# An LSTM with residual: inputs laid out by the host for one transfer a chunk, and sums of weight blocks moved to GpSimd

## The edit

The host hands over the arrays in the order in which the tiles want them: x once by rows (for the residual) and once with its columns on the partitions, h0 turned, Wx and Wh by chunk, the bias by tile. The four transfers of each load, one for each group of 32 partitions, become one; the bias keeps four. The turns of x and h0 on VectorE fall away, and the tile of turned x becomes a double buffer, loaded directly. ScalarE issues the bias ahead of the first x. T1, T2 and T3 are made on GpSimd, before its first maximum over the partitions. The output is written in the order of the tiles and put back by the host.

```diff
-            for ch in chunks:
-                for j in tiles:
-                    engine.dma_start(raw[L * j:L * j + L, ch], view[ch, j]).then_inc(loaded[ch], 16)
+            for ch in chunks:
+                engine.dma_start(raw[:, ch], given[ch]).then_inc(loaded[ch], 16)
...
             def load_x(n, r):
-                for j in range(NJ):
-                    sp.dma_start(x_in[L * j:L * j + B, r], x_view[j, :, bass.ds(n * TB, TB), :]).then_inc(x_loaded[r], 16)
+                sp.dma_start(x_T[:, r].rearrange("p ch t b -> p (ch t b)"), x_cols[n]).then_inc(x_loaded[r], 16)
...
             for j in range(NJ):
-                sc.dma_start(x_in[L * j:L * j + B, 0], x_view[j, :, 0:TB, :]).then_inc(x_loaded[0], 16)
-            for j in range(NJ):
-                sc.dma_start(bias_bc[L * j:L * j + B].rearrange("p (g c) -> p g c", g=4),
-                             bias_view[j].partition_broadcast(B)).then_inc(bias_loaded, 16)
+                sc.dma_start(bias_bc[L * j:L * j + B], bias_view[j].partition_broadcast(B)).then_inc(bias_loaded, 16)
+            sc.dma_start(x_T[:, 0].rearrange("p ch t b -> p (ch t b)"), x_cols[0]).then_inc(x_loaded[0], 16)
...
@@ vector, prepare
-                turn_x(0, 0, 1)
                 v.wait_ge(bias_loaded, 16 * NJ)
...
-                make_t1(0)
-                make_t3(0)
                 scale_of_rows(0)
-                make_t2(0)
                 cut_wx_lo(0, "B11", "B21")
                 make_t4(0)
-                make_t1(1)
                 cut_wx_lo(0, "T1", "T2", "T3")
-                make_t3(1)
                 scale_of_rows(1)
                 largest_weight(0)
-                make_t2(1)
...
-                nc.vector.transpose(h_T[:, :, :], h0_in[:, :].rearrange("p (ch l) -> p ch l", ch=NCH)).then_inc(h_turned, 1)
                 weight_scale(0)
-                turn_x(1, 1, 1)
...
@@ vector, block
-                        if within(n + 3, NB):
-                            turn_x(n + 3, 1 - r, i + 2 + r)
...
@@ gpsimd
+            def make_t1(cp):
+                pool.wait_ge(wx_loaded[cp], 16)
+                nc.gpsimd.tensor_tensor(t1[:, cp], w_block(0, 1)[:, cp], w_block(0, 0)[:, cp], ALU.subtract).then_inc(t1_made, 1)
+
+            def make_t3(cp):
+                pool.wait_ge(wx_loaded[2 + cp], 16)
+                nc.gpsimd.tensor_tensor(t3[:, cp], w_block(1, 1)[:, cp], w_block(0, 1)[:, cp], ALU.subtract).then_inc(t3_made, 1)
+
+            def make_t2(cp):
+
+                pool.wait_ge(raw_done, WX_NTH[cp])
+                pool.wait_ge(wx_summed, WX_NTH[cp])
+                pool.wait_ge(t1_made, cp + 1)
+                pool.wait_ge(t3_made, cp + 1)
+                nc.gpsimd.tensor_tensor(w_block(0, 1)[:, cp], t3[:, cp], w_block(0, 0)[:, cp], ALU.add).then_inc(t2_made, 1)
+
+            for cp in range(2):
+                make_t1(cp)
+                make_t3(cp)
+                make_t2(cp)
             share_xmax(0, 0)
```

More of the change, by code:

```diff
@@ L13, with lstm_residual @@
 AX = mybir.AxisListType
[L16 to L35, removed]
+def lstm_residual(nc, x_rows, x_cols, h0_cols, Wx, Wh, bias, out):
+    NB, P, TB, C = x_rows.shape
+    NCH, _, G = Wx.shape
+    NJ = 4
     L = 32
+    B = P // NJ
+    T = NB * TB
     ZW = 4 * C
     HW = ZW // 2
-    TB = P // B
-    NB = T // TB
     NQ = T // 2
@@ L73, in lstm_residual @@
         bias_d = sb("bias_d", [P, HW])
-        x_in = sb("x_in", [P, 2, TB, C])
         x_abs = sb("x_abs", [P, TB * C], F16)
-        x_T = sb("x_T", [P, NCH, TB, B])
+        x_T = sb("x_T", [P, 2, NCH, TB, B])
         forms = sb("forms", [P, 2, 16, 2 * B])
-        x0_T = forms[:, 1, 8:16].rearrange("p (ch t) s -> p ch (t s)", ch=NCH).rearrange("p ch (t b) -> p ch t b", b=B)
         x_hi = sb("x_hi", [P, 2, 8, 2 * B], F16)
@@ L86, in lstm_residual @@
         y = sb("y", [P, 2, TB, C])
-        h0_in = sb("h0_in", [P, C])
         h_T = sb("h_T", [P, NCH, B])
@@ L115, in lstm_residual @@
         scale_add = sb("scale_add", [P, 5], I32)
-        xmax = sb("xmax", [P, 1])
+        xmax = sb("xmax", [P, 2])
         xmax_all = sb("xmax_all", [P, 2])
@@ L157, in lstm_residual @@
         tables_done = sem("tables_done")
-        h_turned = sem("h_turned")
         zeros_set = sem("zeros_set")
@@ L172, in lstm_residual @@
         z_unscale_set = sem("z_unscale_set")
-        x_turned = sem("x_turned")
         x_scaled = sem("x_scaled")
@@ L211, in lstm_residual @@
         y_done = sem("y_done")
[L213 to L218, removed]
+        bias_view = bias.rearrange("(j w) -> j w", j=NJ)
         HC = C // 2
@@ L278, in taken, with load_weights, flat @@
             return (not isinstance(q, int) or q >= FIRST_PAIR) and within(q, NQ)
-        def load_weights(engine, raw, view, loaded, chunks, tiles):
+        def load_weights(engine, raw, given, loaded, chunks):
             for ch in chunks:
-                for j in tiles:
-                    engine.dma_start(raw[L * j:L * j + L, ch], view[ch, j]).then_inc(loaded[ch], 16)
-        TURNS = (0, 2, 1, 3)
+                engine.dma_start(raw[:, ch], given[ch]).then_inc(loaded[ch], 16)
+        def flat(block):
+            return block.rearrange("p t c -> p (t c)")
         def started(value):
@@ L312, in load_x @@
             def load_x(n, r):
-                for j in range(NJ):
-                    sp.dma_start(x_in[L * j:L * j + B, r], x_view[j, :, bass.ds(n * TB, TB), :]).then_inc(x_loaded[r], 16)
+                sp.dma_start(x_T[:, r].rearrange("p ch t b -> p (ch t b)"), x_cols[n]).then_inc(x_loaded[r], 16)
             def load_res(n, r):
-                for j in range(NJ):
[L318 to L323, removed]
+                sp.dma_start(flat(x_res[:, r]), flat(x_rows[n])).then_inc(res_loaded[r], 16)
+            load_weights(sp, wx_raw, Wx, wx_loaded, WX_ARRIVE)
+            sp.dma_start(h_T[:, :, :].rearrange("p ch b -> p (ch b)"), h0_cols).then_inc(h0_loaded, 16)
             load_x(1, 1)
-            load_weights(sp, wh_raw, wh_view, wh_loaded, range(NCH), TURNS)
+            load_weights(sp, wh_raw, Wh, wh_loaded, range(NCH))
             load_res(0, 0)
[L327 to L331, removed]
+            sp.wait_ge(raw_done, NCH)
+            sp.wait_ge(xmax_done, 1)
+            load_x(2, 0)
+            sp.wait_ge(x_scaled, 2)
+            load_x(3, 1)
             def block(i, n, r):
[L334 to L337, removed]
+                if within(n + 4, NB):
+                    sp.wait_ge(x_scaled, 2 * (n + 2))
+                    load_x(n + 4, r)
                 if within(n + 1, NB):
@@ L344, in block @@
                     sp.wait_ge(y_done, T - 1)
-                    for j in range(NJ):
-                        sp.dma_start(out_view[j, :, T - TB:T - 1, :], y[L * j:L * j + B, r, 0:TB - 1]).then_inc(y_stored[r], 16)
+                    sp.dma_start(flat(out[n, :, 0:TB - 1]), flat(y[:, r, 0:TB - 1])).then_inc(y_stored[r], 16)
                     sp.wait_ge(y_done, T)
-                    for j in range(NJ // 2):
-                        sp.dma_start(out_view[j, :, T - 1, :], y[L * j:L * j + B, r, TB - 1]).then_inc(y_stored[r], 16)
+                    sp.dma_start(out[n, 0:P // 2, TB - 1], y[0:P // 2, r, TB - 1]).then_inc(y_stored[r], 16)
                 else:
                     sp.wait_ge(y_done, n * TB + TB)
-                    for j in range(NJ):
-                        sp.dma_start(out_view[j, :, bass.ds(n * TB, TB), :], y[L * j:L * j + B, r]).then_inc(y_stored[r], 16)
+                    sp.dma_start(flat(out[n]), flat(y[:, r])).then_inc(y_stored[r], 16)
             run_blocks(sp, block)
-            sp.wait_ge(y_stored[0], 16 * NJ * (NB // 2))
-            sp.wait_ge(y_stored[1], 16 * NJ * (NB // 2 + 1))
+            sp.wait_ge(y_stored[0], 16 * (NB // 2))
+            sp.wait_ge(y_stored[1], 16 * (NB // 2 + 2))
         @block_ctx.tensor
@@ L374, in _ @@
             pe.wait_ge(bias_placed, TB)
-            pe.wait_ge(x_turned, 1)
+            pe.wait_ge(x_loaded[0], 16)
             for ch in WX_ARRIVE:
-                pe.wait_ge(wx_loaded[ch], 16 * NJ)
+                pe.wait_ge(wx_loaded[ch], 16)
                 raw = by_tile(wx_raw[:, ch])
@@ L380, in _ @@
                     for j in range(NJ):
-                        mm = add(Z[s][L * j:L * j + B, :], x0_T[:, ch, s, :], raw[:, j])
+                        mm = add(Z[s][L * j:L * j + B, :], x_T[:, 0, ch, s, :], raw[:, j])
                 mm.then_inc(raw_done, 1)
-            pe.wait_ge(h_turned, 1)
+            pe.wait_ge(h0_loaded, 16)
             for ch in range(NCH):
-                pe.wait_ge(wh_loaded[ch], 16 * NJ)
+                pe.wait_ge(wh_loaded[ch], 16)
                 raw = by_tile(wh_raw[:, ch])
@@ L474, in sum_of_x @@
             def sum_of_x(n, r, count):
[L476 to L481, removed]
+                sc.wait_ge(x_loaded[r], 16 * count)
+                if started(n - 1):
+                    sc.wait_ge(xmax_shared, n - 1)
```

(46 more changed lines are left out.)

## The computation

```python
# x (32, 512, 512), h0 (32, 512), Wx and Wh (512, 2048), b (2048), all float32
xW = jnp.einsum('ntd,dg->ntg', x, Wx) + b
def step(carry, xw_t):
    prev_h, prev_c = carry
    a = xw_t + prev_h @ Wh
    i = jax.nn.sigmoid(a[:, :Hd])
    f = jax.nn.sigmoid(a[:, Hd:2 * Hd])
    o = jax.nn.sigmoid(a[:, 2 * Hd:3 * Hd])
    g = jnp.tanh(a[:, 3 * Hd:])
    next_c = f * prev_c + i * g
    next_h = o * jnp.tanh(next_c)
    return ((next_h, next_c), next_h)
(_, _), hs = jax.lax.scan(step, (h0, c0), jnp.swapaxes(xW, 0, 1))
return x + jnp.swapaxes(hs, 0, 1)
```

## Where the time went without the edit

| what | value |
|---|---|
| median of three runs | 2572.73 us (2572.11 to 2573.49) |
| the profiled execution's own time | 2572.24 us |
| its span in the trace | 2570.4 us |
| TensorE (PE) busy | 2515.8 us, 98% |
| VectorE (DVE) busy | 2117.0 us, 82% |
| ScalarE (ACT) busy | 1566.8 us, 61% |
| GpSimd (POOL) busy | 47.9 us, 2% |
| chain that ended last | PE 97%, DVE 1%, ACT 1%, DMA 1% |

### One profiled run, no edit

One profiled execution on the slowest core, in us unless ns is written; L12 is line 12 of the kernel. 1 busy time (PEld: TensorE's weight loads), 2 busy tenths in 40 slices (PEclk: granted clock), 3 DMA queues, 4 the chain that ended last, 5 costly groups with the idle time before them and its releaser, 6 DMA issues.

```text
span 2570.4 us, 166404 instructions
## 1 busy us (share of the span) xinstructions
PE 2515.8 (98%) x67392; PEld 1806.9 (70%) x67392; DVE 2117.0 (82%) x8740; ACT 1566.8 (61%) x5915; POOL 47.9 (2%) x134
## 2 busy tenths in 40 slices
PE   3899999999999999999999999999999999999998
PEld 0677777777777777777777777777777777777775
DVE  5888888888888888888888888888888888888887
ACT  6666666666666666666666666666666666666664
POOL 0000000000000000000000000000000000000000
PEclk7999999999999999999999999999999999999999
DMA  7111111111111111111111111111111111111111
GB/s 157 39 41 37 39 46 37 37 45 41 37 40 45 37 37 46 40 37 42 44 37 37 47 39 37 43 42 37 38 47 38 37 45 41 37 39 46 37 37 27
DMA packets 223581, 109.84 MB, mean 43 GB/s; under 512 B 25280, under 2 KB 222528, under 8 KB 222528
## 3 DMA queue, kind: packets, MB, share of 16 engines
q1 hardware_dynamic: 222304, 108.92, 16.9%
q10 hardware_dynamic: 1248, 0.56, 0.1%
HBM read 75.83 MB, written 33.55 MB: 43 GB/s over the span
## 4 chain that ended last, share of the span: by engine, by line
PE 97%; DVE 1%; ACT 1%; DMA 1%; issue 0%; ACTq 0%; DVEq 0%
PE Z L363 71%; PE run L363 19%; PE extra L363 6%; DMA bias_bc<-in_bias 1%; ACT wh_lo L587 0%; ACT wx_hi L575 0%; DVE wx_lo L809 0%; DVE wh_lo L814 0%; ACT Z L566 0%; ACT wh_hi L578 0%; ACTq L556 0%; DVE h_hi L881 0%; ACT act L542 0%; ACTq L558 0%; DVE gc L898 0%
## 5 line engine op out<-in xcount | busy, mean ns | idle before, releaser
L363 PE MATMUL Z<-wh_hi,hT_hi 128*32 128x512 f16 x8176 | 796.8, 379 | 4.7 <-DVE hT_hi L886 4.0
L363 PE MATMUL Z<-wh_lo,hT_hi 128*32 128x512 f16 x8176 | 796.7, 379 | 0.0
L542 ACT ACTIVATE act<-Z 128x128 f32<-128x128 f32 x1024 | 287.6, 281 | 570.2 <-PE Z L363 570.2
L363 PE MATMUL Z<-wh_hi,hT_lo 128*32 128x512 f16 x8176 | 529.9, 379 | 0.0
L553 ACT ACTIVATE tanh_c<-gc 128x64 f32<-128x64 f32 x1024 | 262.8, 257 | 308.2 <-DVE gc L907 249.1
L363 PE MATMUL run<-wx_hi,x_hi 128*32 128x256 f16 x6096 | 431.5, 273 | 14.8 <-DVE x_lo L706 14.8
L363 PE MATMUL run<-wx_lo,x_hi 128*32 128x256 f16 x6096 | 431.6, 273 | 0.0
L363 PE MATMUL run<-wx_hi,x_lo 128*32 128x256 f16 x6096 | 431.6, 273 | 0.0
L363 PE MATMUL Z<-wx_lo,x_hi 128*32 128x256 f16 x6096 | 431.2, 273 | 0.0
L363 PE MATMUL Z<-wx_hi,x_hi 128*32 128x256 f16 x6096 | 431.2, 273 | 0.0
L363 PE MATMUL Z<-wx_hi,x_lo 128*32 128x256 f16 x6096 | 431.2, 273 | 0.0
(11 more groups left out here) (95 smaller groups left out, 4048.2 us busy)
## 6 DMA issues: line engine op xcount, KB each, us to landing
x_res<-in_x SPq DMA_DIRECT2D x512, 64.0 KB, 2.1
x_in<-in_x SPq DMA_DIRECT2D x508, 64.0 KB, 2.1
out_y<-y SPq DMA_DIRECT2D x508, 64.0 KB, 1.7
wx_raw<-in_Wx SPq DMA_DIRECT2D x16, 256.0 KB, 10.3
wh_raw<-in_Wh SPq DMA_DIRECT2D x16, 256.0 KB, 16.9
x_in<-in_x ACTq DMA_DIRECT2D x4, 64.0 KB, 5.7
bias_bc<-in_bias ACTq DMA_DIRECT2D x4, 64.0 KB, 13.9
out_y<-y SPq DMA_DIRECT2D x4, 48.0 KB, 1.6
```

The source lines that it names most:

```text
L363: return nc.tensor.matmul(out, lhsT, rhs, start=False, stop=last, skip_group_check=True)
L542: nc.scalar.activation(half_gates(act, a)[:, 0:2], half_gates(Z[s], a)[:, 0:2], ACT.Sigmoid, scale=scale).then_inc(gates_done, 1)
```

## Measured

Change in run time: -0.27%.

The changed kernel takes 2565.89 us (median of 11 runs, 2565.02 to 2566.36), 6.84 us less than the 2572.73 us of the kernel before: a ratio of 0.9973 with a 95% interval of 0.9964 to 0.9982. The profiled execution took 2565.98 us, with a span of 2564.2 us. It is faster and inside the forecast range, but the gain is about half of the 12.8 us forecast.

What follows compares the result with a forecast made beforehand. From 70 us on the matrix products on TensorE were taken to set the pace, so only the start could move: 2572.7 - 12.5 (earlier start) - 0.3 (store at the end) = about 2560 us, range 2555 to 2567.

Steps and rivals of the forecast that it cites:

- the sums on GpSimd would cost nothing up to 4 us each: At the start, T1, T2 and T3 on GpSimd: up to 4 us a sum costs nothing; one estimated at 2.4 us.
- an early start, capped at 12.5 us by the weights: Start: ScalarE's chain could begin some 14 us earlier; last Wh chunk, landing near 43 us, limits the gain to 12.5 us.
- nothing for the blocks: Blocks, from 70 us on: the turn of x that VectorE loses is slack beside full TensorE, so no gain is counted.
- 0.3 us for the store at the end: End of the kernel: storing the output in fewer transfers gives perhaps 0.3 us.
- The forecast of a loss: Start: six GpSimd sums of 8 us each finish near 59 us, 11 past 47.74, giving 2584 us; chance of slower 0.06.

## Looking back

### Why the prediction was right in direction and range, and twice too large

**The main cause.** The change does two things that pull against each other in the first 70 us. The new layout alone, with the sums left on VectorE, took 2560.54 us, 12.6 us less than the 2573.14 us of the kernel before beside that run; the sums on GpSimd alone, with the old layout, took 2578.11 us, 5.0 us more; both together 2565.89 us. The layout wins because the bias and the first x go in four times larger pieces: with those two alone sent as before, in pieces of 512 bytes, the bias landed at 22.58 us in place of 10.42 and the kernel took 2576.97 us.

**The step that failed: that the sums on GpSimd would cost nothing up to 4 us each.** The prediction asked only whether each sum would be ready for its readers. That part was judged well: a sum took 2.33 us undisturbed, 3.37 us at most, and none came too late for the cut that needs it. What was left out is their price on VectorE. While a sum of GpSimd runs, VectorE's two-input instruction waits for its end, and the next sum waits for that instruction. The trace of the changed kernel shows it step by step: a sum runs from 19.16 to 21.55 us, VectorE's cut issued at 19.67 us runs after it, the next sum, 2.33 us of work, issued at 21.51 us is done at 24.88, and the second cut ends at 25.96. VectorE lost 7.9 us to four sums in that stretch. Of the six sums of 1.22 us that it was freed of, only three, 3.7 us, had stood there: two had run while it waited for the first row scale, and one came behind the second. The prediction also followed ScalarE alone through the start, but ScalarE had already waited 0.82 us for the second row scale (the factors for the second half of Wx's rows, which VectorE finds behind these cuts). With the sums on GpSimd it waited 5.02 us, longer by 4.2 us, about what VectorE lost less what it was freed of. With the sums back on VectorE the wait was 1.15 us and the kernel 5.35 us faster. The time still fell inside the range, 2555 to 2567 us, 1.1 us from its end, though nothing in the range had been set aside for this price: that is luck. The Trainium skill, "SBUF — State Buffer", section "SBUF: two separate sides", calls the port pair that VectorE and GpSimd share an exclusive lock: of a VectorE instruction with two SBUF inputs and a GpSimd instruction that reads SBUF, the first to start holds it for its whole instruction and the other blocks. The times above agree.

**The step that was right for a wrong reason: an early start, capped at 12.5 us by the weights.** The prediction let the chain on ScalarE start 14 us earlier and then cut that to 12.5 us, because by the old rates the last chunk of Wh should land near 43 us. The start moved by 11.6 us (x in at 13.38 us, where about 10 had been forecast for both), and the transfers ran at 356 GB/s over the first 23 us instead of 210. With the sums left on VectorE the first gates came at 46.19 us in place of 57.58, 11.4 us earlier, without a wait for Wh. So the 12.5 us fits the layout's 12.6 us by luck. With the weights loaded in four transfers a chunk the rate was 213 GB/s again, and the kernel took 2565.64 us: with the sums on GpSimd the rate decides nothing. Whether slow weights would hold back the faster kernel, with the sums on VectorE, was not tried. The margin would be thin: the last chunk of Wh was there at 44.05 us with the slow weights, and the faster kernel's sum of it starts at 44.29.

**Right: nothing for the blocks.** TensorE was busy 100.00 of 100 us before and after, and the 3 us less that VectorE works in that stretch bought nothing.

**A small miss: 0.3 us for the store at the end.** From VectorE's last addition, at 2561.32 us, to the end of the span 2.9 us pass, and 2.8 us passed before (from 2567.60 us): no gain shows from two transfers in place of four there.

**The forecast of a loss.** The prediction's way to a slower kernel was six sums of 8 us each, the last too late for its readers. The sums do cost time, but by holding up instructions of VectorE that don't read them.

### What to carry to other kernels

Work moved to an idle GpSimd is not free for VectorE. Count, for each pair of instructions that would meet as here, a wait for the other's whole instruction; set against it only the work that VectorE is freed of in the same stretch; and move what can run while VectorE is idle. When a change has two independent parts, time each alone: a gain of 6.8 us was 12.6 won and about 5 given back. A small load that starts the longest chain and shares the transfer engines with bulk loads should go in few, large pieces; its bytes say little of when it lands.

### What was not expected of the hardware

- **Taking turns.** A copy of 128x1024 float32 on GpSimd, one input, took 1.04 us and a two-input sum 2.33 us undisturbed; beside VectorE's cuts up to 2.03 and 3.37 us. Both stretched VectorE: two cuts that take 2.47 us took 3.86 us beside copies and 6.29 us beside sums.
- **One transfer for 128 partitions.** Over the first 23 us the transfers ran at 356 GB/s with the weights as one transfer a chunk and at 213 GB/s with the same weights as four transfers of 32 partitions, 8 KB a row in either.
- **Small pieces beside a bulk load.** Behind the first x, the 0.25 MB of the bias landed at 22.58 us in pieces of 512 bytes, with all transfers together at 345 GB/s, and by 11.48 us in pieces of 2 KB. The Trainium skill, "DMA: Bandwidth & Descriptors", section "Queues, rings and completion order", says that each transfer engine takes packets from its queues in turn. A wait that grows with the number of pieces, 1152 against 336 in the profile's count, would fit that; no run here shows the turns themselves.
